# A two-block graph network on one core: 32x32 squares turned on VectorE and moved through DRAM in place of transposes on TensorE, and the second layer one group later

**Profile.** One profiled execution on the slowest core, in us unless ns is written; L12 is line 12 of the kernel. 1 busy time (PEld: TensorE's weight loads), 2 busy tenths in 40 slices (PEclk: granted clock), 3 DMA queues, 4 the chain that ended last, 5 costly groups with the idle time before them and its releaser, 6 DMA issues.

```text
span 2884.2 us, 79208 instructions
## 1 busy us (share of the span) xinstructions
PE 2819.1 (98%) x25472; PEld 2669.2 (93%) x25472; DVE 2141.5 (74%) x7644; ACT 1631.4 (57%) x5276; POOL 780.3 (27%) x844
## 2 busy tenths in 40 slices
PE   4999999999999999999999999999999999999996
PEld 4999999999999999999999999999999999999995
DVE  4677777777777777777777777777777777777775
ACT  4555655655655555556556556555555565565562
POOL 0222322222223222223222222232222232222222
PEclk8999999999999999999999999999999999999998
DMA  3111111111111111111111111111111111111100
GB/s 121 40 49 40 47 49 40 42 55 40 42 51 44 42 40 49 48 40 47 49 40 42 55 40 42 51 43 42 40 49 47 40 47 49 40 42 55 40 31 31
DMA packets 69303, 132.66 MB, mean 46 GB/s; under 512 B 8080, under 2 KB 36240, under 8 KB 69264
## 3 DMA queue, kind: packets, MB, share of 16 engines
q1 hardware_dynamic: 68400, 131.17, 13.6%
q10 hardware_dynamic: 864, 0.99, 0.1%
HBM read 81.80 MB, written 25.17 MB: 37 GB/s over the span
## 4 chain that ended last, share of the span: by engine, by line
PE 97%; DVE 1%; issue 1%; ACT 1%; POOL 0%; DMA 0%; SPq 0%; POOLq 0%; DVEq 0%
PE ps L872 25%; PE ps L873 24%; PE ps L874 24%; PE ps L929 6%; PE ps L996 6%; PE ps L918 4%; PE ps L940 3%; PE ps L1003 2%; PE ps L956 1%; PE ps L949 1%; ACT scored L487 0%; DVE w_lo L598 0%; DMA res<-in_w 0%; DVE scored L646 0%; ACT w_hi L459 0%
## 5 line engine op out<-in xcount | busy, mean ns | idle before, releaser
L872 PE MATMUL ps<-hT_hi,w_lo 128*128 128x256 f32 x2304 | 657.2, 285 | 6.6 <-POOL hT_lo L419 6.6
L873 PE MATMUL ps<-hT_lo,w_hi 128*128 128x256 f32 x2304 | 645.6, 280 | 0.0
L874 PE MATMUL ps<-hT_hi,w_hi 128*128 128x256 f32 x2304 | 644.8, 280 | 0.0
L487 ACT ACTIVATE scored<-scored,neg_max 128x128 f32<-128x128 f32 x1536 | 594.7, 390 | 17.1 <-DVE neg_max L646 13.6
L524 ACT ACTIVATE nT_hi<-ps 128x512 fp32r<-128x512 f32 x384 | 227.3, 592 | 524.3 <-PE ps L874 524.3
L872 PEld LDWEIGHTS ps<-hT_hi,w_lo 128*128 128x128 f32 x2304 | 433.6, 188 | 22.2 <-issue 3.9
L873 PEld LDWEIGHTS ps<-hT_lo,w_hi 128*128 128x128 f32 x2304 | 434.2, 188 | 0.0
L874 PEld LDWEIGHTS ps<-hT_hi,w_hi 128*128 128x128 f32 x2304 | 432.9, 188 | 0.0
L703 DVE TENSOR_TENSOR nT_lo<-ps,nT_hi 128x512 fp32r<-128x512 f32 x384 | 264.3, 688 | 201.9 <-ACT nT_hi L524 201.8
L646 DVE CUSTOM_DVE_ANT_0 scored<-ps,bias 128x128 f32<-128x128 f32 x1536 | 347.2, 285 | 67.3 <-PE ps L918 67.3
L872 PE MATMUL ps<-xT_hi,w_lo 128*128 128x256 f32 x1152 | 338.0, 293 | 27.9 <-POOL xT_lo L390 15.8
(11 more groups left out here) (94 smaller groups left out, 6677.9 us busy)
## 6 DMA issues: line engine op xcount, KB each, us to landing
xT_raw<-in_xT SPq DMA_DIRECT2D x64, 384.0 KB, 3.3
x_nat<-in_x SPq DMA_DIRECT2D x64, 384.0 KB, 3.0
x_kept<-x SPq DMA_DIRECT2D x64, 384.0 KB, 2.6
out<-res SPq DMA_DIRECT2D x64, 384.0 KB, 3.6
adj<-in_adj SPq DMA_DIRECT2D x128, 128.0 KB, 2.9
adj<-in_adjT SPq DMA_DIRECT2D x64, 128.0 KB, 3.0
z<-in_w SPq DMA_DIRECT2D x8, 192.0 KB, 3.3
hlin<-in_w SPq DMA_DIRECT2D x7, 192.0 KB, 4.5
```

The costliest lines, as they stand in the source:

```text
L487: last = nc.scalar.activation(scored[:, s, cols], scored[:, s, cols], ACT.Exp, bias=neg_max[:, b, n:n + 1], scale=-1.0, accum_out=row_sum[ ...
L872: nc.tensor.matmul(out_, a_lo, b_hi, start=start, stop=False)
L873: nc.tensor.matmul(out_, a_hi, b_lo, start=False, stop=False)
L874: return nc.tensor.matmul(out_, a_hi, b_hi, start=False, stop=stop)
```

**Old kernel.**

| what | value |
|---|---|
| time, median of 3 | 2886.18 us |
| profiled execution, its own time | 2886.11 us |
| its span in the trace | 2884.2 us |
| granted TensorE clock, mean share of full speed | 0.992 |
| TensorE matmul busy | 2819.1 us (98%) |
| VectorE busy | 2141.5 us (74%) |
| ScalarE busy | 1631.4 us (57%) |
| GpSimd busy | 780.3 us (27%) |
| DMA: packets, bytes, mean rate | 69303, 132.66 MB, 46 GB/s |
| chain that ended last | PE 97%, DVE 1%, issue 1%, ACT 1% |

**Reference program.**

```python
# block 0
q, k, v = x @ Wq + bq, x @ Wk + bk, x @ Wv + bv             # 12 heads of 32
s = q @ k.T / sqrt(32) + beta * adj;  s = where(adj > 0, s, -9e15)
x1 = layernorm(x + softmax(s) @ v)
# block 1, two layers l
h = x1
for l in range(2):
    n_left, n_right = h @ W_left[l].T, h @ W_right[l].T
    u = (h @ n_left.T) * upper(adj) + (h @ n_right.T) * lower(adj.T)    # over sqrt(384)
    e = exp(u) * adj;  att = e / (sum(e) + 1e-10)
    ctx = att @ (h @ W_lin[l].T + b_lin[l])
    h = relu((ctx - mean) / (std + 1e-3) * ln_a[l] + ln_b[l])
out = layernorm(x1 + h)
```

**Patch.** No block is transposed on TensorE any more. VectorE turns each 32x32 square in place within its 32 partitions (`nc.vector.transpose`); the squares are then written to an area in DRAM by four transfers of 32 partitions (`park`) and read back by one (`fetch`), which exchanges the order of the squares. The tiles `scored`, `probsT`, `o`, `x1T` and y are laid out by squares. ScalarE's copies from PSUM of the probabilities and of the output go; the low part of x1 moves from VectorE to GpSimd, the high part of the first layer's result from VectorE to ScalarE. The result x1 is kept in DRAM and read back, the second layer runs one group later with its own adjacency tile and gate, the pipeline has one more stage (`gone`), and the order of every engine and the bank plan are new. The products on TensorE are the same.

```diff
+            def park(area, src, events_):
+                for i in range(NQ):
+                    sp.dma_start(area[:, :, i].rearrange("j k e -> k j e"), src[i * SQ:(i + 1) * SQ]) \
+                        .then_inc(events_.sem, 16)
+            def fetch(dst, area, events_):
+                sp.dma_start(dst, area.rearrange("j k i e -> (j k) (i e)")).then_inc(events_.sem, 16)
...
# SyncE, one step
+                if behind: park_probs(behind, 0)
+                if leaving: park_x1(leaving)
+                if behind: park_probs(behind, 1)
+                if behind: fetch_probs(behind, 0)
+                if leaving: fetch_x1(leaving)
+                if behind: load_x(behind)
+                if behind: fetch_probs(behind, 1)
+                if behind: park_o(behind, 0)
+                if last: park_y(last)
+                if behind: fetch_o(behind, 0)
...
+                if behind: park_o(behind, 1)
...
+                if last: fetch_y(last)
+                if behind: fetch_o(behind, 1)
...
# VectorE
+            def turn_probs(g, b):
+                dve.wait_ge(probs_ready.sem, g.value(probs_ready, FB * b + FB))
+                squares = scored[:, b].rearrange("p c h q -> p (c h q)")
+                nc.vector.transpose(squares, squares).then_inc(probs_turned.sem, 1)
+            def turn_o(g, b):
...
+                nc.vector.transpose(o_turned[:, b],
+                                    ps[tile][:, 0:D].rearrange("p (f a q) -> p a f q", f=FB, a=NQ)) \
+                    .then_inc(oT_turned.sem, 1)
+            def turn_x1(g, b):
...
+                nc.vector.transpose(x1_turned[:, :, b], x1[:, b].rearrange("p (f c q) -> p c f q", f=FB, c=NQ)) \
+                    .then_inc(x1_was_turned.sem, 1)
+            def turn_y(g, b):
...
+                nc.vector.transpose(y0[:, :, b], y0[:, :, b]).then_inc(y_turned.sem, 1)
-            def x1T_low(g, b):
...
-            def h1_high(g, b):
...
# ScalarE
-            def copy_pT(g, b, blk):
...
-            def copy_oT(g, b):
...
# TensorE
-            def transpose_probs(g, b, blk):
...
-            def o_to_nodes(g, b):
...
-            def transpose_x1(g, b):
...
-            def transpose_y(g, b):
...
             def attend(g, b):
-                pe.wait_ge(pT_ready.sem, g.value(pT_ready, FB * b + FB))
+                pe.wait_ge(pT_moved[b].sem, g.value(pT_moved[b], 16))
...
-                                                probsT[:, b, blk, h * N:(h + 1) * N], start=True, stop=True,
+                                                probsT[:, b, :, blk * HB + h], start=True, stop=True,
# the steps of the pipeline
-            for step in range(-1, 5):
+            for step in range(-1, 6 + LAG):
...
-            for step in range(NG - 1, NG + 4):
+            for step in range(NG - 1, NG + 5):
```

More of the change, by code:

```diff
@@ L27 @@
 STAGES = 4 * G
+LAG = 1
 ONES = 2
+SQ = 32
+NQ = P // SQ
 NBANKS = 8
@@ L121, in residual_graph_blocks @@
         inv_sum = sb("inv_sum", [P, G, H])
-        probsT = sb("probsT", [P, G, FB, HB * N])
-        oT = sb("oT", [P, G, FB, N])
+        probsT = sb("probsT", [P, G, NQ, H, SQ])
+        turned = sb("turned", [P, G * NQ * FB * SQ])
+        o_turned = turned[:].rearrange("p (b a f q) -> p b a f q", b=G, a=NQ, f=FB)
+        o = sb("o", [P, G, NQ, FB, SQ])
         res0 = sb("res0", [P, G, D])
@@ L129, in residual_graph_blocks @@
         x1 = sb("x1", [P, G, D])
-        adj1 = sb("adj1", [P, 2, G, N])
-        gate = sb("gate", [P, G, 2, N])
+        x1_turned = turned[:].rearrange("p (c b f q) -> p c b f q", c=NQ, b=G, f=FB)
+        x1T = sb("x1T", [P, NQ, G, FB, SQ])
+        adj1 = [sb(f"adj1_{l}", [P, 2, G, N]) for l in range(L)]
+        gate = [sb(f"gate{l}", [P, G, 2, N]) for l in range(L)]
         x1_kept = sb("x1_kept", [P, G, D])
@@ L157, in residual_graph_blocks, with area @@
         rstd2 = sb("rstd2", [P, G])
+        def area(name, n):
+            return nc.dram_tensor(name, (NQ, SQ, NQ, n), F32).ap()
+        probs_area = [area(f"probs_area{b}", H * SQ) for b in range(G)]
+        o_area = [area(f"o_area{b}", FB * SQ) for b in range(G)]
+        x1T_area = area("x1T_area", G * FB * SQ)
+        y_area = area("y_area", G * FB * SQ)
+        x1_kept_area = nc.dram_tensor("x1_kept_area", (NG, P, G, D), F32).ap()
         ps = [ctx.enter_context(nc.psum_tensor(f"ps{b}", [P, 512], F32)) for b in range(NBANKS)]
@@ L164, in residual_graph_blocks @@
         adj0_loaded = events("adj0_loaded", 16)
-        adj1_loaded = events("adj1_loaded", 32)
+        adj1_loaded = [events(f"adj1_loaded{l}", 32) for l in range(L)]
+        x1_stored = events("x1_stored", 16)
         x1_kept_ready = events("x1_kept_ready", 16)
+        probs_parked = [events(f"probs_parked{b}", 16 * NQ) for b in range(G)]
+        o_parked = [events(f"o_parked{b}", 16 * NQ) for b in range(G)]
+        x1_parked = events("x1_parked", 16 * NQ)
+        y_parked = events("y_parked", 16 * NQ)
+        pT_moved = [events(f"pT_moved{b}", 16) for b in range(G)]
+        o_moved = [events(f"o_moved{b}", 16) for b in range(G)]
+        x1T_moved = events("x1T_moved", 16)
+        yT_moved = events("yT_moved", 16)
         stored = events("stored", 16)
@@ L215, in residual_graph_blocks @@
[L215 to L221, removed]
+        gate_ready = [events(f"gate_ready{l}", 1) for l in range(L)]
+        n_done = [events(f"n_done{l}", FB) for l in range(L)]
+        n_hi_ready = [events(f"n_hi_ready{l}", FB) for l in range(L)]
@@ new lines, in residual_graph_blocks @@
+        n_split = [events(f"n_split{l}", FB) for l in range(L)]
+        u_done = [events(f"u_done{l}", 1) for l in range(L)]
+        u_gated = [events(f"u_gated{l}", 1) for l in range(L)]
+        u_ready = [events(f"u_ready{l}", 1) for l in range(L)]
+        exp_ready = [events(f"exp_ready{l}", 1) for l in range(L)]
+        att_ready = [events(f"att_ready{l}", 1) for l in range(L)]
+        hlin_done = [events(f"hlin_done{l}", G) for l in range(L)]
+        hlin_ready = [events(f"hlin_ready{l}", G) for l in range(L)]
@@ new lines, in residual_graph_blocks @@
+        ctx_done = [events(f"ctx_done{l}", G) for l in range(L)]
+        sum_att_ready = [events(f"sum_att_ready{l}", G) for l in range(L)]
+        inv_att_ready = [events(f"inv_att_ready{l}", G) for l in range(L)]
+        z_ready = [events(f"z_ready{l}", G) for l in range(L)]
+        stats1_ready = [events(f"stats1_ready{l}", G) for l in range(L)]
+        mv1_ready = [events(f"mv1_ready{l}", 1) for l in range(L)]
+        std1_ready = [events(f"std1_ready{l}", 1) for l in range(L)]
+        den1_ready = [events(f"den1_ready{l}", 1) for l in range(L)]
@@ L222, in residual_graph_blocks @@
+        inv1_ready = [events(f"inv1_ready{l}", 1) for l in range(L)]
+        y_ready = [events(f"y_ready{l}", G) for l in range(L)]
+        y_turned = events("y_turned", G)
+        h1T_hi_ready = events("h1T_hi_ready", FB)
+        h1T_ready = events("h1T_ready", 1)
+        h1T_split = events("h1T_split", 1)
         y_scaled = events("y_scaled", G)
@@ L259, in emptied, with wait_layer_before @@
             if what == "scores": return scores_biased, FB * at[0] + FB
[L260 to L268, removed]
+            if what == "oT": return oT_turned, at[0] + 1
+            if what == "n": return n_split[at[0]], at[1] + 1
+            if what == "u": return u_gated[at[0]], 1
+            if what == "hlin": return hlin_ready[at[0]], at[1] + 1
+            return z_ready[at[0]], at[1] + 1
+        def wait_layer_before(engine, g, l, events_, n, wrap=None):
+            of = Group(g.step, g.off + (LAG if l else -1 - LAG), False)
+            if not isinstance(g.step, int) or 0 <= of.index() < NG:
+                value = of.value(events_[1 - l], n)
+                engine.wait_ge(events_[1 - l].sem, wrap(engine, value) if wrap else value)
         def tile_before(g, bank, what, at):
@@ L281, in tile_before, with load_weights @@
             return None, 0
+        def load_weights(engine, c0, c1):
+            for c in range(c0, c1):
+                if c >= STAGES:
+                    engine.wait_ge(w_lo_ready, c - STAGES + 1)
+                engine.dma_start(stage[c % STAGES], w[:, c // FB, c % FB, :]) \
+                    .then_inc(stage_loaded[c % STAGES], 16)
         block = ctx.enter_context(nc.Block())
-        STEP_OF = (1, 0, -1, -2, -3, -4)
+        STEP_OF = (1, 0, -1, -2, -3, -4, -5)
         def schedule(engine_loop, body):
@@ L302, in _ @@
         def _(sp):
[L303 to L312, removed]
             def load_xT(g):
@@ new lines, in fetch_o, with park_x1 @@
+            def fetch_o(g, b):
+                sp.wait_ge(o_parked[b].sem, apart(sp, g.value(o_parked[b], 16 * NQ)))
+                if not g.first:
+                    sp.wait_ge(o_scaled.sem, apart(sp, g.value(o_scaled, b + 1 - G)))
+                fetch(o[:, b].rearrange("p i f q -> p (i f q)"), o_area[b], o_moved[b])
+            def park_x1(g):
```

(238 more changed lines are left out.)

391 lines of the change are left out of this document (136 added, 255 removed).

**Forecast.** The prediction took TensorE to bound the kernel, with VectorE close behind: 2594 us of TensorE's work, 60 us of waits and about 25 us for the extra pipeline step gave 2680 us, between 2600 and 2830.

**After the run.** New time over old: 1.0465, so slower.

The changed kernel takes 3022.55 us, the median of four runs (3007.63 to 3030.55), against 2886.26 us: a ratio of 1.0465, 95% interval 1.0445 to 1.0485. It is slower by 136 us.

A forecast was written before the change was run, and what follows sets the result against it.

The forecast's parts named there:

- The transposes leave TensorE, and its own work falls to 40.5 us a group: TensorE: transposes at four lines, some 290 us, leave; its other products stay, ending near 2594 us, 40.5 us a group.
- VectorE's busy time becomes 2400 us and leaves 3 us a group for waits: VectorE: 2141 us, less 142 us for two lines, plus 401 us of turns; 37.5 us a group.
- A hop, one transfer to or from DRAM, takes 2.6 us, and two of them 5 to 6 us: DRAM transfers: two in turn per tensor, so the attention's output returns to VectorE at least 5 to 6 us after turning.
- Some 1 us a group above TensorE's 40.5: VectorE waits for the attention's output to return, expected to add some 1 us a group, 60 us in all.
- About 25 us for the pipeline's extra step: Whole pipeline: one extra step was expected to add about 25 us to the time.
- The way to the other side: Hops twice as long under heavier traffic stall VectorE's fixed order 8.7 us a group, giving 2957 us; slower had chance 0.13.

**Why the prediction was wrong.**

The forecast was 2680 us, 206 us faster; the change made the kernel 136 us slower. The main cause: in every step VectorE turns the probabilities of the group's second graph late in its fixed order. They need 12 us to DRAM and back before `attend`, TensorE's product of them with v, and VectorE's order up to the next turn waits for TensorE's work behind `attend`. That loop takes 45.27 us a step, where the kernel before took 43.67 us. With the turn of the second graph moved ahead of the gating of u, and nothing else changed, the kernel took 2796.9 us instead of 3022.55. The longer steps make 101 of the 138.6 us by which the spans differ; the rest is a later start and a longer end.

- **The transposes leave TensorE, and its own work falls to 40.5 us a group: right.** The forecast took 290 us off, 4.5 us a group. The steady step of the kernel before, 43.67 us, was all TensorE; with half of the probabilities' bytes left out TensorE was busy 39.0 us a step at full clock, 4.6 us less. The 40.5 us are a 64th of the whole time and held the start and the end of the kernel as well; for a steady step the same subtraction gives 39.1 us.
- **VectorE's busy time becomes 2400 us and leaves 3 us a group for waits: the size roughly right, the use of it wrong.** It became 2486 us. The turns took 433 us where 401 were forecast. x1, the result of the first layernorm, took 152 us instead of 55.5, because it now ran beside GpSimd: put ahead of the split of x into high and low parts, which releases GpSimd's subtraction, it took 58.6 us. But the load was not the limit. With the turn of the second graph moved, VectorE was busy for 90% of a span of 2795 us instead of 3023; with most of the last layernorm left out, 75 us of VectorE's work outside the loop, the time moved by 7.5 us.
- **A hop, one transfer to or from DRAM, takes 2.6 us, and two of them 5 to 6 us: wrong for the tensor that mattered.** The 2.6 us are those of a store of 384 KB at a mean traffic of 46 GB/s. The probabilities are 768 KB a graph. In the step that was followed the last of four writes was issued 1.4 us behind the turn and landed 3.5 us later, and the read landed 6.9 us after its issue (medians 3.1 and 6.4 us); from the end of the turn to `attend` it was 12.0 us. The forecast looked at the attention's output, whose return cost VectorE 3.4 us in all.
- **"Some 1 us a group above TensorE's 40.5", 60 us in all: the step that failed.** It set each engine's sum beside the others and added a small wait of VectorE; it did not follow the probabilities around the step. A loop's period is the sum of its parts, here 22.1 us of TensorE, 12.1 us of VectorE and 12.0 us of transfers in the step that was followed, whatever the engines' loads are. Its mean of 45.27 us lies 6.1 us above the 39.1 us of a steady step, so the term of 60 us came to about 390 us over the 63 steps.
- **The clock has no term in the forecast, and no reason is given: an omission.** Behind a wait of 3 us TensorE ran for 2.5 us at 0.50 of full speed; the mean over the kernel was 0.945 instead of 0.992. TensorE was busy 41.0 us a step instead of the 39.0 at full clock, so about 2 of the 6.1 us are the clock's.
- **About 25 us for the pipeline's extra step: somewhat too small.** The first `attend` began 9 us later, and the end behind the last one was 28 us longer: 37 us.
- **The way to the other side was seen in kind.** The forecast said that slower hops would stall VectorE's order and give 2957 us, at a chance of 0.13 for slower. The stall came from the probabilities and sat in front of TensorE's `attend`; the forecast had it at the output.

Whether some order reaches the forecast stays open. The fastest one with all of the work, with both the turn and x1 moved ahead, took 2765.41 us; there VectorE waited 107.8 us at the turn for ScalarE's exponentials.

The Trainium skill's page "DMA: Bandwidth & Descriptors", section "Anatomy of one DMA — SWDGE (gpsimd) path", gives a transfer about 2.0 us plus its bytes over 436 GB/s, for GpSimd's queue; as an estimate that makes 3.8 us for the read of 768 KB and 2.5 us for a write of 192 KB. Here, from SyncE's queue with four writes issued one behind the other and traffic of 322 GB/s in one such wait, 6.4 and 3.1 us were measured (medians); the measurement decides.

**What to carry to other kernels.**

Before work is moved off the busiest engine onto a round trip, follow each tensor once around the step, through every fixed order that it ties together, and add up the loop: its sum is a lower bound on the step, and idle engines do not shorten it. Price each hop by the row nearest in bytes, with the issues of a split transfer, and start the longest hop first: one line moved in VectorE's order was worth 226 us here, while work taken away outside the loop was worth next to nothing. Count more for a wait of the matmul engine than the wait itself: here the granted clock fell to 0.50 for some 2.5 us behind it, about 2 us a step.

**What the runs showed of the hardware.**

An instruction of VectorE between two SBUF tiles can take several times as long beside GpSimd. The trace of the changed kernel, x1's two instructions and the subtraction of GpSimd beside them:

```profile
1524.16 2.40 DVE L785 TENSOR_SCALAR x<-res,mv,rstd 128x384 f32<-128x384 f32 x2
...
1524.48 1.86 POOL L476 TENSOR_TENSOR xT_lo<-xT_raw,xT_hi 128x768 fp32r<-128x768 f32 x1 [1.31 <-DVE xT_hi L696]
```

One of these instructions took from 467 to 2018 ns; put ahead of the split that releases GpSimd, their mean fell from 1231 to 499 ns. Two other instructions of the loop behave alike: u and att took 1.24 and 1.28 us beside GpSimd's scaling and shift of y (lines 522 and 524) in the step that was followed. In the next step u took 0.42 us, and the GpSimd instruction beside it took 1.44 us instead of 1.10. The Trainium skill's page "VectorE: DVE Perf Modes", section "Two Vector instructions with no wait between them", names a second SBUF read interface, shared with GpSimd, through which VectorE reads when an instruction has two SBUF inputs or runs in a two-port mode. The trace agrees with a shared path, but no run here shows which one it is.

A turn of 128x384 took 0.55 us from SBUF and 0.58 us from PSUM, one of 128x1536 took 1.77 us: about 1.15 to 1.5 ns a column. In the loop the turn of the probabilities held 1.7 us, and their way through DRAM 12.0 us.
